# A six-layer windowed-attention network on eight cores: another order of its pipelined loop, more zero products in the fill, waits that lengthen TensorE's program, and larger portions of weights

### Which function is being tuned?

```python
def attn_layer(x, Wqkv, qs, ksc, Wo):        # 16 heads of 64, windows of 32
    q, k, v = (sh(t) for t in jnp.split(x @ Wqkv, 3, -1))
    q = l2norm(q) * qs; k = l2norm(k) * ksc
    q = q * cos * scale + rotate_half(q) * sin * scale
    k = k * cos * inv + rotate_half(k) * sin * inv
    out = local_attention(q, k, v)           # this window of keys and the one before
    return out.transpose(0, 2, 1, 3).reshape(b, n, INNER) @ Wo
def ffn_layer(x, g, bln, W1, b1, W2, b2):
    xn = layer_norm(x) * g + bln
    a, gate = jnp.split(xn @ W1 + b1, 2, -1)
    return a * gelu(gate) @ W2 + b2
x = x + layernorm(gated_linear_attention(layernorm(x)))
h = layernorm(x)
for i in range(6):
    h = attn_layer(shift_tokens(h), ...) + h
    h = ffn_layer(shift_tokens(h), ...) + h
return x + layernorm(h)
```

### What does the change do?

The order of calls changes on TensorE, ScalarE, VectorE and GpSimd in the fill, the loop and the drain. `keep_busy(b, n)` multiplies zeros n times; more such calls stand in the prologue and the fill. `shift_pieces(10)` puts ten waits that are long satisfied, which are five instructions, into each step on TensorE. SyncE loads a layer's weights in portions of 512 KB (the feed-forward weights are smaller) at two points of the step, where it loaded portions of 256 KB at four. The orders of the drain and of the prologue on VectorE are left out here.

```diff
--- before.py
+++ after.py
@@ -54,6 +54,7 @@
 BLOCK_ORDER = (0, 2, 1, 3)
 RSQRT_SEED = 0x5F3759DF
 WARM_START = 9
+STEP_SHIFT = 10
 ROW_HALVES = ((0, 0), (64, 1))
 
 SPAN = 512
@@ -256,37 +257,25 @@
             if i > 0:
                 wait(eng, v_halo[i % 3], 16 * (i // 3 + (i % 3 > 0)))
 
-        def keys_queries_part(sp, l, part):
-            first = (INNER, INNER + BANK, 0, BANK)[part]
-            sp.dma_start(wkq[l % 2][:, part * BANK:(part + 1) * BANK],
-                         Wqkv[l][:, first:first + BANK]).then_inc(wkq_in[l % 2], 16)
...
+        def load_keys_queries(sp, l, half):
+            first = (1 - half) * INNER
+            sp.dma_start(wkq[l % 2][:, half * INNER:(half + 1) * INNER],
+                         Wqkv[l][:, first:first + INNER]).then_inc(wkq_in[l % 2], 16)
+
+        def load_values(sp, l):
+            sp.dma_start(wv[l % 2][:, :], Wqkv[l][:, 2 * INNER:3 * INNER]).then_inc(wv_in[l % 2], 16)
+
+        def load_mix(sp, l):
+            sp.dma_start(wo[l % 2][:, :, :], Wo[l].rearrange("(h p) d -> p h d", p=P)).then_inc(wo_in[l % 2], 16)
+
+        def load_hidden_in(sp, l):
+            sp.dma_start(w1[l % 2][:, :], W1[l]).then_inc(w1_in[l % 2], 16)
...
             whole = HIDDEN // P
...
+            sp.dma_start(w2[l % 2][:, 0:whole, :],
+                         W2[l][0:whole * P, :].rearrange("(c p) d -> p c d", p=P)).then_inc(w2_in[l % 2], 16)
+            sp.dma_start(w2[l % 2][0:HIDDEN - whole * P, whole, :], W2[l][whole * P:HIDDEN, :]).then_inc(w2_in[l % 2], 16)
...
-                    def portion(part):
-                        if refill and a.n >= NWIN - 3:
-                            (keys_queries_part, values_mix_part, hidden_part)[a.n - (NWIN - 3)](sp, l, part)
...
                     if refill:
                         sp.wait_ge(v_done, per(old, 2, 2))
                         sp.wait_ge(wo_done, old.index + 1)
-                        if a.n == NWIN - 1:
+                        if a.n == NWIN - 3:
+                            load_keys_queries(sp, l, 0)
+                        elif a.n == NWIN - 2:
+                            load_values(sp, l)
+                        elif a.n == NWIN - 1:
                             sp.wait_ge(y2_done, old.index + 1)
-                    portion(0)
+                            load_hidden_in(sp, l)
                     if a.index + 1 < NT:
                         after = tile(a.index + 1)
                         sp.wait_ge(s_done, per(a, 2, 2))
                         wait(sp, pv_done, a.index - 1)
                         sp.dma_start(vs[after.buf][0:WIN, :], vn[a.buf][P - WIN:P, :]).then_inc(v_halo[after.buf], 16)
-                        portion(1)
                     wait(sp, gate_done, a.index)
-                    portion(2)
-                    wait(sp, y2_done, a.index)
-                    portion(3)
+                    if refill:
+                        if a.n == NWIN - 3:
+                            load_keys_queries(sp, l, 1)
+                        elif a.n == NWIN - 2:
+                            load_mix(sp, l)
+                        elif a.n == NWIN - 1:
+                            load_hidden_out(sp, l)
...
                 for s in range(3, NT - 2):
                     t0, t1, t2, t3 = (tile(s - back) for back in range(4))
                     if t2:
-                        normalise(t2, 1, 0)
+                        normalise(t2, 0, 0)
                         normalise(t2, 0, 1)
                         normalise(t2, 1, 1)
+                    if t3:
+                        edge(t3)
                     if t1:
                         add_turned(t1, 0, 0)
+                    if t0:
+                        turn_table(t0)
+                    if t1:
                         add_turned(t1, 0, 1)
                         add_turned(t1, 1, 0)
-                    if t0:
-                        turn_table(t0)
                     if t3:
                         inverse_deviation(t3)
                     if t2:
                         probabilities(t2)
                     if t1:
                         add_turned(t1, 1, 1)
-                    if t2:
-                        edge(t2)
-                    if t1:
-                        normalise(t1, 0, 0)
+                        normalise(t1, 1, 0)
...
@@ -654,6 +649,11 @@
             def _(pe):
                 def turn(dst, src):
                     return nc.tensor.transpose(dst, src, ident)
+
+                def shift_pieces(n):
+
+                    for _ in range(n):
+                        pe.wait_ge(const_ready, 4)
 
                 def keep_busy(b, n):
 
...
+                keep_busy(7, 10)
                 pe.wait_ge(ident_loaded, 16)
                 turn_rows(0)
                 keep_busy(7, 2)
@@ -755,9 +756,11 @@
                         key_rows(kk + 1)
                     query_rows(kk)
                 pe.wait_ge(vT_out, 1)
+                keep_busy(0, 3)
                 pe.wait_ge(decay_ready, 1)
                 pe.wait_ge(state_masked, 1)
                 pe.wait_ge(silu_ready, 1)
+                keep_busy(0, 2)
                 nc.tensor.matmul(bank(0)[:, 0:P], idle[:, :], idle[:, :], start=True, stop=False, skip_group_check=True)
                 pe.wait_ge(summed, SUMMED - 1)
...
@@ -957,55 +960,65 @@
                 tail_turn(0)
                 tail_mix(0)
                 tail_turn(1)
+                tail_turn(2)
                 tail_mix(1)
-                tail_turn(2)
+                tail_mix(2)
                 tail_turn(3)
-                tail_mix(2)
                 tail_mix(3)
+                keep_busy(7, 16)
                 tail_back(0)
+                keep_busy(7, 2)
                 project_keys(f0, 0)
+                tail_back(1)
+                project_keys(f0, 1)
                 project_queries(f0, 0)
-                project_keys(f0, 1)
-                tail_back(1)
                 project_queries(f0, 1)
-                project_queries(f1, 0)
                 tail_back(2)
+                tail_back(3)
                 project_values(f0, 0)
                 project_values(f0, 1)
+                keep_busy(4, 7)
+                project_queries(f1, 0)
+                project_queries(f1, 1)
                 project_keys(f1, 0)
                 project_keys(f1, 1)
-                project_queries(f1, 1)
-                tail_back(3)
                 turn_heads(f0, 1, 0)
+                keep_busy(4, 1)
                 turn_heads(f0, 0, 0)
+                keep_busy(4, 3)
                 turn_heads(f0, 0, 1)
                 turn_heads(f0, 1, 1)
+                keep_busy(4, 3)
                 scores(f0, 0)
                 scores(f0, 1)
                 project_values(f1, 0)
                 project_values(f1, 1)
                 project_keys(f2, 0)
+                keep_busy(4, 5)
                 project_keys(f2, 1)
                 turn_probabilities(f0, 0)
                 turn_probabilities(f0, 1)
+                keep_busy(4, 3)
                 values(f0)
                 turn_heads(f1, 0, 0)
                 turn_heads(f1, 1, 0)
                 project_queries(f2, 0)
                 project_queries(f2, 1)
-                mix_heads(f0)
                 turn_heads(f1, 1, 1)
                 turn_heads(f1, 0, 1)
-                turn_middle(f0)
+                mix_heads(f0)
+                pe.wait_ge(xs_ready, 8)
                 scores(f1, 0)
                 scores(f1, 1)
+                turn_middle(f0)
+                project_values(f2, 0)
+                keep_busy(7, 8)
                 turn_normalised(f0)
-                project_values(f2, 0)
+                hidden(f0, 0)
                 hidden(f0, 1)
-                hidden(f0, 0)
                 project_values(f2, 1)
+                turn_probabilities(f1, 1)
                 turn_probabilities(f1, 0)
-                turn_probabilities(f1, 1)
                 mix_hidden(f0)
                 values(f1)
 
@@ -1015,12 +1028,10 @@
                         project_keys(t0, 0)
                         project_keys(t0, 1)
                         project_queries(t0, 0)
-                    if t1:
-                        turn_heads(t1, 0, 0)
-                    if t0:
                         project_queries(t0, 1)
                     if t1:
                         turn_heads(t1, 1, 0)
+                        turn_heads(t1, 0, 0)
                     if t2:
                         mix_heads(t2)
                     if t1:
@@ -1031,14 +1042,16 @@
                     if t1:
                         scores(t1, 0)
                         scores(t1, 1)
+                    shift_pieces(STEP_SHIFT)
                     if t2:
                         turn_normalised(t2)
+                        hidden(t2, 1)
                     if t0:
                         project_values(t0, 0)
+                    if t2:
+                        hidden(t2, 0)
+                    if t0:
```

(246 more changed lines are left out.)

160 lines of the change are left out of this document (65 added, 95 removed).

### What does the profiler show before the change?

The page is one execution under the profiler, slowest core; times in us unless marked ns, Lnnn a source line. Parts: engine busy times, 40 slices in busy tenths (PEclk is TensorE's granted clock), DMA queues, the critical chain, the costliest instruction groups (busy, mean ns, idle before and its releaser), DMA issues.

```text
span 458.7 us, 16097 instructions; the slowest of 8 cores (452.5 to 458.7 us)
## 1 busy us (share of the span) xinstructions
PE 381.3 (83%) x6517; PEld 270.8 (59%) x6517; DVE 345.6 (75%) x818; ACT 267.9 (58%) x489; POOL 264.7 (58%) x356
## 2 busy tenths in 40 slices
PE   6997586879898897988979889698888798897785
PEld 5744333556665675656757566475665566565684
DVE  3399587697887978779787797778677697978343
ACT  1540343566667767577684767568475666765651
POOL 3148857467567584765838558283755636674312
PEclk8899888899999999999999999999999999999998
DMA  7991010101011222222222222222230411010000
GB/s 188 305 276 43 1 34 14 38 13 37 24 38 39 69 74 82 75 80 59 84 81 75 79 60 82 61 81 57 63 111 30 117 44 52 14 36 15 23 18 17
DMA packets 21301, 30.84 MB, mean 67 GB/s; under 512 B 2046, under 2 KB 13324, under 8 KB 21228
## 3 DMA queue, kind: packets, MB, share of 16 engines
q1 hardware_dynamic: 21228, 29.81, 22.8%
HBM read 19.78 MB, written 0.20 MB: 44 GB/s over the span
## 4 chain that ended last, share of the span: by engine, by line
PE 26%; DVE 25%; issue 23%; POOL 13%; ACT 11%; DMA 1%; POOLq 0%; DVEq 0%; SPq 0%; ACTq 0%
PE PS L900 7%; POOL kq L510 6%; DVE kq L1552 5%; DVE kq_sin L1552 5%; PE PS L791 4%; ACT L1230 4%; PE PS L869 4%; PE PS L931 3%; DVE ss L1570 3%; DVE u L1642 3%; ACT ge L1241 3%; POOL kq L517 2%; DVE ex L1619 2%; DVE mx L1613 2%; PE PS L656 1%
## 5 line engine op out<-in xcount | busy, mean ns | idle before, releaser
L510 POOL TENSOR_TENSOR kq<-kq,kq_sin 128x512 f32<-128x512 f32 x76 | 102.5, 1369 | 5.9 <-DVE kq_sin L1552 5.2
L517 POOL TENSOR_TENSOR kq<-kq,inv 128x512 f32<-128x512 f32 x76 | 77.0, 1043 | 34.1 <-DVE inv L1600 34.0
L1552 DVE TENSOR_TENSOR kq<-PS,turn_tab 128x512 f32<-128x512 f32 x76 | 51.8, 684 | 38.7 <-PE PS L791 38.7
L791 PE MATMUL PS<-wkq,XS 128*128 128x512 f32 x152 | 76.2, 626 | 1.2 <-ACT XS L1179 0.7
L541 POOL TENSOR_TENSOR pn<-ex,er 128x512 f32<-128x512 f32 x19 | 19.8, 1042 | 73.6 <-DVE er L1629 73.6
L1188 ACT ACTIVATE sqr<-PS 128x512 f32<-128x512 f32 x76 | 45.2, 599 | 19.8 <-DVE kq_sin L1552 19.7
L1552 DVE TENSOR_TENSOR kq_sin<-PS,turn_tab 128x512 f32<-128x512 f32 x76 | 51.5, 681 | 0.0
L656 PEld LDWEIGHTS PS<-const_sb,kq 128*128 128x128 f32 x304 | 35.5, 141 | 19.8 <-issue 16.9
L1570 DVE TENSOR_REDUCE ss<-sqr 128x16 f32<-128x1024 f32 x38 | 45.6, 1207 | 0.8 <-ACT sqr L1188 0.7
L656 PE MATMUL PS<-const_sb,kq 128*128 128x128 f32 x304 | 42.6, 274 | 2.6 <-POOL kq L517 1.8
L1258 ACT ACTIVATE o_T<-PS 128x512 f32<-128x512 f32 x38 | 20.6, 594 | 39.4 <-PE PS L900 39.4
(11 more groups left out here) (152 smaller groups left out, 756.0 us busy)
## 6 DMA issues: line engine op xcount, KB each, us to landing
vs<-vn SPq DMA_DIRECT2D x19, 384.0 KB, 4.1
wkq<-in_Wqkv SPq DMA_DIRECT2D x24, 256.0 KB, 3.5
w_v<-in_Wqkv SPq DMA_DIRECT2D x12, 256.0 KB, 3.2
w_o<-in_Wo SPq DMA_DIRECT2D x12, 256.0 KB, 3.6
vs<-vn SPq DMA_DIRECT2D x18, 128.0 KB, 2.4
w<-in_W SPq DMA_DIRECT2D x12, 170.5 KB, 2.6
scales<-in_turn_scales SPq DMA_DIRECT2D x1, 768.0 KB, 11.5
w<-in_W SPq DMA_DIRECT2D x6, 128.0 KB
```

The source lines that it names most:

```text
L510: nc.gpsimd.tensor_tensor(part, part, head_half(kq_sin, n, j), ALU.add).then_inc((k_sum, q_sum)[n], 1)
L517: nc.gpsimd.tensor_tensor(part, part, by.unsqueeze(2).to_broadcast([P, 8, DH]), ALU.mult).then_inc((k_hat, q_hat)[n], 1)
L791: return nc.tensor.matmul(bank(b), XS[:, t.col:t.col + P], w, start=True, stop=True)
L1552: return nc.vector.tensor_tensor(dst.rearrange("p h (c e) -> p h c e", c=2), src if c == 0 else src[:, :, ::-1, :], tab.unsqueeze(1).to_br ...
```

### How long did it take before?

| | before |
|---|---|
| median of 3 runs | 462.32 us (457.78 to 464.18) |
| profiled execution, its own time | 460.51 us |
| its span on the slowest core | 458.7 us (cores 452.5 to 458.7) |
| busy PE, PEld | 381.3 us (83%), 270.8 us (59%) |
| busy DVE, ACT, POOL | 345.6 us (75%), 267.9 us (58%), 264.7 us (58%) |
| mean granted clock of TensorE, slowest core | 0.974 |
| HBM read | 19.78 MB |

### What happened to the run time?

The kernel now needs 2.6% less time.

The kernel after takes 0.9736 of the time of the kernel before (95% interval 0.9689 to 0.9784), about 2.6% less. Three of its six runs had two cores of one die slowed and are left out of the ratio; the other three took 448.3, 449.5 and 452.0 us.

What follows compares the result with a forecast made beforehand. The prediction took the loop to be bound by a chain of waits round each step through TensorE, VectorE and ScalarE, which the change leaves. Sum: 462.3 - 3.2 - 4 - 2 - 1.5 = about 451.5 us, range 443 to 460.

Steps and rivals of the forecast that it cites:

- Both maxima and both differences of the softmax in a row on VectorE: Loop softmax: without two norm-chain links between them, first maximum to second exponential shrinks from 2.78 to about 2.5 us; 3.2 us saved.
- The extra instructions only move the stalls: Scores and values on TensorE: stalls without visible releaser, 5.5 and 3.6 us in six places, fall elsewhere; 2 us saved, loosely.
- It would end slower if a stall came into every step: Loop: extra instructions or larger transfers put a 1.5 us stall into each of 14 steps, about 466 us; chance of slower 0.08.
- Zeros in the fill: Fill: zero products keep the clock up where TensorE waits; of 6 us some hides behind GpSimd, 4 us counted.
- the three stretches at 0.57 to 0.78: TensorE work of 6.21, 7.49 and 7.11 us at clocks 0.57, 0.77 and 0.78; full clock takes 2.7, 1.7 and 1.6 us less.
- the first stretch: First of three slow-clock stretches: 6.21 us of TensorE work at clock 0.57, 2.7 us less at full clock.
- The drain: End of the kernel, after the loop: its new order was put at 1.5 us saved.
- The larger portions of weights cost nothing: Weight loads: the larger portions are needed a layer later and should cost nothing.

### Why the forecast of 451.5 us held, and which of its terms did not

The time fell to 0.9736 of what it was because TensorE's stalls left the loop (5.0 us of the 10.1 us by which the median core's span shrank), the step became 0.25 us shorter (3.3 us in 13 steps) and the fill 3.6 us shorter; the drain gave 1.8 us back. A stall here is a time in which TensorE stands still although no other engine holds it up. The main cause is the smallest edit, the ten waits per step that lengthen TensorE's program by five instructions: without them the changed kernel took 1.0093 of the time before. That the total came within about 2 us of the forecast is partly luck, as two terms missed in opposite ways: the stalls gave 3.0 us more than forecast and the drain 3.3 us less.

- **Both maxima and both differences of the softmax in a row on VectorE, forecast 0.23 us per step, 3.2 us.** Right, mechanism and size. The undisturbed step went from 19.35 to 19.10 us, and with the old order put back alone it was 19.36 us again.
- **The extra instructions only move the stalls; forecast 2 us, loosely.** This is the term that was mis-sized. The stalls do not move about: all 150 that I counted inside scores and values, in eight traces, stand where the count of TensorE's instructions leaves the remainder 187 by 256. In each of them TensorE went on 2.2 to 3.0 us behind the start of a packet of 16,384 bytes on the instruction queue: its next instructions came too late. In 74 the 256 instructions up to there had run in under 3.6 us; in the other 76 they had taken 5.0 us or more, and the packet had started late, 2.7 to 10.2 us behind the place before. With five more, three steps hold 2048 instructions and the places rest at harmless spots; with 2033 they drifted into the scores and values in the second half of the loop. The waits alone, put into the old kernel, took 5.0 us off 13 steps (0.9853 of the time); without them the changed kernel takes 1.0093 of the old time, 3.7% more than with them. Its 13 steps are some 14 us longer: a stall is often followed by another at the next place, and the clock also falls to half (1.2 GHz) behind some of them. The forecast had the spots as lines and durations, and did not ask how far apart they stand in the program.
- **It would end slower if a stall came into every step.** It did not, but the mechanism was real and near: 40 waits more, once, ahead of the loop brought five stalls of about 2 us and took the gain away (0.9987).
- **Zeros in the fill, forecast 4 us.** The clock did stay up: the three stretches at 0.57 to 0.78 stand at 1.00. The fill ended 3.6 us earlier, near the forecast, but that holds the new order of the fill as well. With waits in the place of the zeros the clock fell again and the fill took 9.1 us more; since those waits cost time themselves, the share of the zeros isn't settled. Of the 2.7 us forecast for the first stretch nothing came: on the slowest cores its ten zero products end at 13.55 us, where the rows of x had been turned from 9.79 us on, and the end of the prologue came 1.2 us later; in the median core the first projection began at 54.6 us, where it had been 54.7.
- **The drain, forecast 1.5 us faster.** Wrong in sign: 77.0 became 78.8 us. On the slowest core one stall of 2.2 us stands in its scores and the clock is 0.60 from 400 to 410 us; before, it was 1.00 there. The order itself does not seem to cost the time: with 40 more waits ahead of the loop the same drain, whose places then lie 20 instructions earlier, had no stall in its scores or values and took 76.1 us, 0.9 less than before. With the zeros replaced by waits, the three cores with no such stall and full clock up to 410 us took 76.3 to 76.4 us. What the stall and the clock cost singly is open: two cores of the kernel after had no such stall in the drain, but the clock fell to half there twice, and they took 78.5 us.
- **The larger portions of weights cost nothing.** Right: with the old portions the kernel took 0.9741 of the time before, against 0.9736.

### What carries over to other kernels?

Count the instructions between the stalls that no releaser explains. If they are a fixed distance apart, find which dense stretch holds a whole such distance, and pad the loop so that its period and the distance fit; then every later edit of the program ahead of the loop must be checked for the shift that it makes. Dense stretches are not the whole of it: 76 of the 150 stalls counted here ended longer ones, so only the trace of the padded program tells whether they went. A gain measured for an edit that adds or takes instructions ahead of such a loop may be the shift's and not the edit's.

### What did the runs show of the hardware?

- TensorE's 150 stalls inside dense work stood at one remainder by 256 instructions in all eight traces, with packets of 16,384 bytes on the instruction queue, as many as such places in every core (52 before, 53 after). The Trainium skill, "Runtime: NRT & Kernel Launch", section "Instruction fetch mechanics", has instructions come in blocks of 16 KiB, 256 instructions, the next being fetched while the current one runs; the traces agree. It calls the cost of a crossing mostly hidden, because instructions are dispatched more slowly than they arrive. That holds for most crossings here. It fails in dense code: 256 instructions, at least 245 of them scores or values, ran in 1.6 to 3.3 us, and TensorE went on 2.2 to 3.0 us behind the start of the packet, which itself began 0.86 us or more behind the crossing before it, in all 150 stalls.
- Some packets start much later, up to 7.9 us behind the crossing in the kernel before, and then even a block that ran for 9.1 us ended in a stall of 1.70 us. Of the 150 stalls, 76 ended blocks of 5.0 us or more in this way. What holds the packets back is open; the portions of weights made no difference (0.9741 of the time before with the old ones, 0.9736 with the new).
- A stall of about 2 us within dense work was followed by half clock in many cases: without the waits three windows of the loop with stalls stood at a granted clock of 0.83 to 0.92, those without at 1.00, and eight projections took 5.40 us where they took 3.70 us. On the slowest core of the kernel before, stalls of 2.3 and 1.7 us in the loop left it at 1.00.
- TensorE spent about 0.11 us on each instruction that only waits for a semaphore long satisfied (62 in 6.88 us).
